# Another order of rows and loads, and T sums on GpSimd, in a pairwise product kernel

### What is the reference?

```python
row_idx, col_idx = np.triu_indices(16, k=1)
p = emb_inputs[:, row_idx]        # (2048, 120, 256)
q = emb_inputs[:, col_idx]
out = jnp.einsum('bpe,pef->bpf', p, weight) * q + bias
```

### What was edited?

The rows of pass 0 have 5, 1, 3 and 6 pairs instead of 5, 6, 1 and 3, those of pass 1 have 5, 3, 6 and 1 instead of 5, 6, 3 and 1. The table of loads has another order, other places and other turns, and `ROUND_LEFT` (turns left in a row when the next source is rounded) and `SUM_LEFT` (when the next row's T sums are made) follow. The last turn also ends a Strassen pair. The T sums of all rows but the first are made by GpSimd, at the end of its turn.

```diff
 PLAIN_TURN = (False, 2)
 ROW_PLANS = (
     (0, 1, (3, 8, 6, 4, 7), (PLAIN_TURN, PLAIN_TURN, (True, 1), (True, 1))),
-    (0, 0, (3, 8, 4, 6, 7, 5), ((True, 1), (True, 1), (True, 1), (True, 1))),
     (0, 3, (4,), (PLAIN_TURN,)),
     (0, 2, (3, 8, 4), (PLAIN_TURN, PLAIN_TURN, PLAIN_TURN)),
+    (0, 0, (3, 8, 4, 6, 7, 5), ((True, 1), (True, 1), (True, 1), (True, 1))),
     (1, 1, (3, 8, 4, 6, 7), ((True, 1), (True, 1), (True, 2))),
+    (1, 2, (3, 8, 4), (PLAIN_TURN, PLAIN_TURN, PLAIN_TURN)),
     (1, 0, (3, 8, 4, 6, 7, 5), ((True, 1), (True, 1), (True, 1), (True, 1))),
-    (1, 2, (3, 8, 4), (PLAIN_TURN, PLAIN_TURN, PLAIN_TURN)),
     (1, 3, (4,), (PLAIN_TURN,)),
 )
 ROWS = len(ROW_PLANS)
...
 
 
 FIELD_LOADS = (
-    (0, 3, 1, None), (0, 8, 2, None), (0, 0, 3, None), (0, 4, 4, None), (0, 6, 5, None),
-    (0, 7, 6, 1), (0, 5, 0, 4), (0, 2, 3, 5), (1, 1, 7, 6),
-    (1, 3, 6, 8), (1, 8, 5, 8), (1, 0, 3, 9), (1, 4, 0, 9), (1, 6, 1, 10), (1, 7, 2, 11),
-    (1, 5, 4, 13), (1, 2, 7, 15),
+    (0, 3, 1, None), (0, 8, 2, None), (0, 6, 3, None), (0, 4, 4, None), (0, 7, 5, None),
+    (0, 2, 6, 1), (0, 0, 0, 3), (1, 1, 6, 6), (0, 5, 7, 7), (1, 3, 0, 8),
+    (1, 8, 1, 10), (1, 4, 2, 10), (1, 6, 4, 11), (1, 2, 5, 12), (1, 7, 3, 12),
+    (1, 0, 6, 13), (1, 5, 7, 16),
 )
 PLACES = 8
 LEAD_WEIGHTS = 4
...
 
 
 
-ROUND_LEFT = {0: 2, 1: 3, 2: 0, 3: 1, 4: 2, 5: 3, 6: 1}
-SUM_LEFT = {0: (1, 0), 3: (1, 1), 4: (1, 0)}
+ROUND_LEFT = {0: 1, 1: 0, 2: 1, 3: 3, 4: 1, 5: 1, 6: 2}
+SUM_LEFT = {2: (1, 0), 3: (2, 1), 5: (1, 0)}
 
 
 def rounds_next(turn):
...
 
             def last_plain(turn):
 
-                pe.wait_ge(s_multiplied, 4 * len(STRASSEN))
-                if turn.k == 0:
-                    pe.wait_ge(x_lo_ready, TILES * (turn.row + 1))
+                b = turn.b
+                product_3(b)
+                pe.wait_ge(x_lo_ready, TILES * (turn.row + 1))
+                pe.wait_ge(s_multiplied, 4 * (len(STRASSEN) - 1))
                 for k, (half, piece) in enumerate(LAST_PIECES):
+                    if k == 1:
+                        product_4(b)
+                    if k == len(LAST_PIECES) - 1:
+                        pe.wait_ge(s_multiplied, 4 * len(STRASSEN))
                     pe.wait_ge(w_lo_ready, half.count + 1)
                     pe.wait_ge(multiplied, half.before.count + 1)
                     for c in range(CHUNKS):
...
                         round_row(turn.row + 1, 0)
                     if a is None and not splits_next(turn):
                         round_row(turn.row + 1, 1)
-                if not early and turn is not TURNS[-1]:
-                    add_plain_bias(turn.halves[0])
+                if not early:
+                    if turn is not TURNS[-1]:
+                        add_plain_bias(turn.halves[0])
                     if b:
                         add_c1_bias(b, turn.prior.h_c1)
                 if b:
...
                 pool.wait_ge(s_summed, 4 * s.n + 3)
                 nc.gpsimd.tensor_tensor(s34_raw[:, s.n % 2, 1], raw_of(s)[:, A12], s_raw[:, 1], ALU.subtract
                                         ).then_inc(s_summed, 1)
+
+            def sum_t(row, k, one, other):
+                n = TROWS.index(row)
+                pool.wait_ge(t_lo_ready[k], n)
+                nc.gpsimd.tensor_tensor(t_raw[:, k], one, other, ALU.subtract).then_inc(t_summed[k], 1)
+
+            def sum_t1_t3(row):
+
+                pool.wait_ge(x_hi_ready, TILES * (row + 1))
+                sum_t(row, T1, first(row)[:, 0, tile(1)], first(row)[:, 0, tile(0)])
+                sum_t(row, T3, first(row)[:, 1, tile(1)], first(row)[:, 0, tile(1)])
+
+            def sum_t2_t4(row):
+                n = TROWS.index(row)
+                pool.wait_ge(t_summed[T1], n + 1)
+                sum_t(row, T2, first(row)[:, 1, tile(1)], t_raw[:, T1])
+                pool.wait_ge(t_summed[T2], n + 1)
+                sum_t(row, T4, first(row)[:, 1, tile(0)], t_raw[:, T2])
 
             def low_a11(s):
                 pool.wait_ge(a11_hi_ready, s.n + 1)
...
                     low_a22(a)
                 if coming:
                     sum_s4(coming)
+                if sums_t1_t3(turn):
+                    sum_t1_t3(turn.row + 1)
+                if sums_t2_t4(turn):
+                    sum_t2_t4(turn.row + 1)
 
         @block.vector
         def _(dve):
...
                 nc.vector.tensor_tensor(t_split[:, LO, k], t_raw[:, k], t_split[:, HI, k].bitcast(F32), ALU.subtract
                                         ).then_inc(t_lo_ready[k], 1)
 
-            def sum_t(row, k, one, other):
-                n = TROWS.index(row)
-                if n > 0:
-                    dve.wait_ge(t_lo_ready[k], n)
+            def sum_t_row_0(k, one, other):
                 nc.vector.tensor_tensor(t_raw[:, k], one, other, ALU.subtract).then_inc(t_summed[k], 1)
-
-            def sum_t1_t3(row):
-
-                dve.wait_ge(x_hi_ready, TILES * (row + 1))
-                sum_t(row, T1, first(row)[:, 0, tile(1)], first(row)[:, 0, tile(0)])
-                sum_t(row, T3, first(row)[:, 1, tile(1)], first(row)[:, 0, tile(1)])
-
-            def sum_t2_t4(row):
-                n = TROWS.index(row)
-                dve.wait_ge(t_summed[T1], n + 1)
-                sum_t(row, T2, first(row)[:, 1, tile(1)], t_raw[:, T1])
-                dve.wait_ge(t_summed[T2], n + 1)
-                sum_t(row, T4, first(row)[:, 1, tile(0)], t_raw[:, T2])
 
             def free_stages(h):
 
...
                     low_row(turn.row + 1, 0)
                 if lowers_next(turn, 1) and not splits_next(turn) and not (lowers_both(turn) and has_t(turn.row)):
                     low_row(turn.row + 1, 1)
-                if sums_t1_t3(turn):
-                    sum_t1_t3(turn.row + 1)
-                if sums_t2_t4(turn) and not sums_t1_t3(turn):
-                    sum_t2_t4(turn.row + 1)
 
             def prepare_row_late(turn):
                 if lowers_next(turn, 1) and lowers_both(turn) and has_t(turn.row):
                     low_row(turn.row + 1, 1)
-                if sums_t2_t4(turn) and sums_t1_t3(turn):
-                    sum_t2_t4(turn.row + 1)
 
 
             nc.vector.memset(t_split[:, HI, 0].bitcast(F32), 0.0).then_inc(zeroed, 1)
...
             for t in range(TILES):
                 for c in range(CHUNKS):
                     low_row_0(t, c)
-            sum_t1_t3(0)
-            sum_t2_t4(0)
+            sum_t_row_0(T1, first(0)[:, 0, tile(1)], first(0)[:, 0, tile(0)])
+            sum_t_row_0(T3, first(0)[:, 1, tile(1)], first(0)[:, 0, tile(1)])
+            dve.wait_ge(t_summed[T1], 1)
+            sum_t_row_0(T2, first(0)[:, 1, tile(1)], t_raw[:, T1])
+            dve.wait_ge(t_summed[T2], 1)
+            sum_t_row_0(T4, first(0)[:, 1, tile(0)], t_raw[:, T2])
             for turn in TURNS:
                 a, b = turn.a, turn.b
                 early = len(turn.halves) <= 1
```

### What did one profiled run look like?

One profiled execution on the slowest core, in us unless ns is written; L12 is line 12 of the kernel. 1 busy time (PEld: TensorE's weight loads), 2 busy tenths in 40 slices (PEclk: granted clock), 3 DMA queues, 4 the chain that ended last, 5 costly groups with the idle time before them and its releaser, 6 DMA issues.

```text
span 192.7 us, 3252 instructions; the slowest of 8 cores (191.0 to 192.7 us)
## 1 busy us (share of the span) xinstructions
PE 168.8 (88%) x698; PEld 133.1 (69%) x698; DVE 135.1 (70%) x166; ACT 133.8 (69%) x224; POOL 97.0 (50%) x155
## 2 busy tenths in 40 slices
PE   6597837978979999999998998999719999998992
PEld 4375616766868888868865877887517888886882
DVE  1276706699997875685996899998724885859253
ACT  3435378259999786777767977399196687497463
POOL 0115617838668764213296998845618354224110
PEclk9999995899999999999999999999966999999999
DMA  4999999994999999999999999999964555556546
GB/s 68 270 265 321 333 360 321 374 339 173 209 267 316 316 290 418 234 293 338 322 334 325 327 337 374 386 327 286 378 278 165 218 218 218 219 214 244 202 175 260
DMA packets 14563, 54.49 MB, mean 283 GB/s; under 512 B 1744, under 2 KB 2000, under 8 KB 12496
## 3 DMA queue, kind: packets, MB, share of 16 engines
q1 hardware_dynamic: 11232, 38.82, 58.0%
q10 hardware_dynamic: 3312, 15.47, 26.2%
HBM read 22.82 MB, written 31.46 MB: 282 GB/s over the span
## 4 chain that ended last, share of the span: by engine, by line
PE 42%; DMA 20%; issue 11%; DVE 10%; ACT 8%; SPq 4%; POOL 2%; ACTq 1%; DVEq 0%; POOLq 0%
DMA fields<-xt 20%; PE parts L557 18%; PE sums L533 14%; PE parts L533 7%; DVE staged L1008 2%; ACT staged L750 2%; DVE t_raw L971 2%; DVE staged L1012 2%; DVE x_split L958 1%; PE parts L549 1%; ACT x_split L720 1%; SPq L430 1%; SPq L452 1%; DVE t_split L964 1%; SPq L434 1%
## 5 line engine op out<-in xcount | busy, mean ns | idle before, releaser
L533 PE MATMUL sums<-x_split,w_plain 128*128 128x512 f32 x264 | 67.4, 398 | 0.3 <-DVE staged L1008 0.3
L533 PEld LDWEIGHTS sums<-x_split,w_plain 128*128 128x128 f32 x264 | 50.9, 193 | 11.7 <-issue 0.7
L557 PE MATMUL parts<-t_split,w_strassen 128*128 128x512 f32 x156 | 45.0, 410 | 13.0 <-ACT parts L736 10.2
L873 POOL TENSOR_TENSOR w_plain<-raw,w_plain 128x256 fp32r<-128x256 f32 x34 | 28.9, 849 | 50.2 <-ACT w_plain L679 50.1
L750 ACT ACTIVATE staged<-staged,biases 128x1024 f32<-128x1024 f32 x32 | 36.7, 1151 | 19.4 <-DVE staged L1008 19.4
L557 PEld LDWEIGHTS parts<-t_split,w_strassen 128*128 128x128 f32 x156 | 29.5, 195 | 23.2 <-issue 17.7
L1012 DVE TENSOR_TENSOR staged<-parts,fields 128x512 f32<-128x512 f32 x52 | 34.6, 684 | 3.5 <-DMA fields<-xt 1.6
L1008 DVE TENSOR_TENSOR staged<-sums,fields 128x1024 f32<-128x1024 f32 x23 | 28.0, 1219 | 10.2 <-PE sums L533 10.0
L557 PE MATMUL parts<-x_split,w_strassen 128*128 128x512 f32 x117 | 31.8, 396 | 0.5 <-DVE staged L1008 0.5
L557 PEld LDWEIGHTS parts<-x_split,w_strassen 128*128 128x128 f32 x117 | 22.2, 191 | 5.8 <-issue 1.2
L533 PE MATMUL parts<-x_split,w_plain 128*128 128x512 f32 x96 | 23.4, 392 | 2.6 <-DVE staged L1008 1.2
(11 more groups left out here) (42 smaller groups left out, 170.6 us busy)
## 6 DMA issues: line engine op xcount, KB each, us to landing
out<-staged SPq DMA_DIRECT2D x58, 512.0 KB, 12.4
fields<-xt ACTq DMA_DIRECT2D x12, 1024.0 KB, 13.5
fields<-xt SPq DMA_DIRECT2D x4, 1024.0 KB, 20.5
raw<-wt ACTq DMA_DIRECT2D x11, 256.0 KB, 7.8
fields<-xt SPq DMA_DIRECT2D x4, 256.0 KB, 7.8
fields<-xt SPq DMA_DIRECT2D x2, 512.0 KB, 9.6
raw<-wt SPq DMA_DIRECT2D x4, 256.0 KB, 16.6
out<-staged SPq DMA_DIRECT2D x3, 256.0 KB, 2.7
```

The costliest lines, as they stand in the source:

```text
L533: mm = pe.matmul(bank, w_plain[:, w, m, PLAIN_BLOCK[m][c]], x_split[:, turn.row % 2, x, c, tile(t)], start=(c == 0 and w == HI and x == HI ...
L557: mm = pe.matmul(parts[:, bank], w_strassen[:, w, weights], samples(x), start=(opens and w == HI and x == HI), stop=(closes and w == LO), ...
L873: nc.gpsimd.tensor_tensor(w_plain[:, LO, half.m], raw_of(half.unit)[:, half.m::2], w_plain[:, HI, half.m].bitcast(F32), ALU.subtract).then ...
```

### What were the times without the change?

| | before |
|---|---|
| time, median of 3 runs | 194.17 us (194.03 to 201.99) |
| profiled execution: time / span of its slowest core | 194.22 / 192.7 us |
| TensorE busy | 168.8 us (88%), 698 matmuls |
| VectorE busy | 135.1 us (70%) |
| ScalarE busy | 133.8 us (69%) |
| GpSimd busy | 97.0 us (50%) |
| DMA | 54.49 MB, mean 283 GB/s |

### Faster or slower?

Run time went down by 2.8%.

| | before | after |
|---|---|---|
| time | 194.35 us | 189.24 us |
| ratio after / before, 95% interval | | 0.972 (0.966 to 0.978) |
| profiled execution: time / span | 194.22 / 192.7 us | 189.3 / 187.8 us |
| TensorE busy | 168.8 us | 168.2 us |
| VectorE busy | 135.1 us | 127.0 us |

The kernel became faster by 2.8% in the ratio, 5.1 us between the medians. Each kernel had one execution of four in a slower state of the chip (201.99 and 192.70 us), which the ratio leaves out.

The account below looks back on a forecast made before the run. TensorE was taken as the base load, 168.8 of 192.7 us busy, with its losses in a few stretches where loads of fields set the order. 194.2 - 5 - 5 + 1 + 0.5 = about 185.7 us, range 180.5 to 191.5.

Parts of the forecast that it names:

- The head: First 60 us: taking role 0 out of the head's loads and putting 6 third wins 5 of 10 us.
- The second pass: From 130 to 150 us: starting the load of the second pass's role 2 a turn ahead wins 5 of 7 us.
- GpSimd's T sums: 12 of 16 T sums leave VectorE for GpSimd, about 1.7 us each there; 1 us charged for later weights.
- The end: Last turn, now with a Strassen pair's three products and results: costs another 0.5 us.
- The strongest way not to be faster: Earlier loads push stores back and GpSimd's sums delay low weights, eating 8 of 10 us: 193 us; within 2%, 0.18.

### Why was the prediction right, and too high in its gain?

The prediction said 185.7 us within 180.5 to 191.5, and faster; the kernel took 189.24 us, from 194.35 us. The direction was right; the gain was 5.1 us, not 8.5.

**The main cause of the gain: fields are loaded before the engines stand in front of them.** This was forecast, and runs show it in both places. In the changed kernel with only the head's loads in the old order, VectorE waited 6.43 us for role 6 and TensorE 6.2 us for what came of it. The two cores whose clock stayed up (a mean of 0.96 or more) took 193.0 and 194.5 us, where the changed kernel's take 186.3 us and those of the kernel before 190.4 us. With only the load of the second pass's role 2 moved into the turn that rounds it, ScalarE waited 4.85 us for it, and four such cores took 193.6 us at the median.

**The head, the first 60 us: 5 of 10 us forecast, with a part of the wait left.** The prediction took the second row's source, role 0, out of the loads that ScalarE stood in front of, ahead of the copy of product 1. That happened: TensorE's wait for that copy there fell from 4.2 to 1.1 us. Role 4, still fourth, was waited for by VectorE for 4.5 us. At 60 us the changed kernel was 26 matmuls ahead on the slowest core, 5.8 us at 45 in 10 us. The term was right in size. The old head under the new rows costs more than it did under the old ones, since VectorE had waited only 1.57 us for role 6 in the kernel before; so the 7 to 8 us of that run are not the size of this term.

**The second pass: 5 of 7 us forecast.** The 10.55 us load left the chain that ended last. With the load put back, windows at a clock of 0.81 missed 3 us, and four cores at full clock took about 7 us more than the changed kernel's. The mechanism was right and the size is of that order. Little of it is seen in the measured gain, as a new hole lies behind it: from 120 to 160 us the changed kernel did 148 matmuls and the one before 145, and without the hole it is 166.

**What failed: the sum ended with these two terms, 1 us for GpSimd's sums and 0.5 us for the end, and had no term for what the new rows do to TensorE.** The new order puts both six-pair rows, which open with a Strassen pair, behind plain turns, and the new table has T2, one of the four sums of the source's quarters that such a row opens with, summed in the last of them. ScalarE waits 3.1 and 3.5 us for it, with two bias additions and the copy of product 1 behind that in its order; TensorE stands 2.2 us at each opening and then runs at a fallen clock (0.83 over the next 10 us). From 60 to 80 us the changed kernel did 65 matmuls on its slowest core where the one before did 90, so the first pass kept nothing of the head's gain there. With the T sums on VectorE and T2 and T4 summed one turn earlier the kernel took 183.8 us, and its cores' spans were 4.5 us shorter than with the sums on VectorE in the late place. That 4.5 us is larger than the 3.5 us by which the time was missed.

**A gain without a term, which was luck.** From 100 to 120 us every core of the changed kernel did 89 or 90 matmuls, those of the one before 77 to 79, about 2.7 us. There the five-pair row of the second pass opens, before behind plain turns, with 1.6 us of TensorE waiting for VectorE, and after behind a row of Strassen pairs, with none. The prediction named neither this border nor the two that became worse, and the two omissions partly cancel. No run tested it alone; it is read from the two traces.

**GpSimd's T sums: 1 us charged.** With the sums back on VectorE and all else as changed, cores at full clock took 185.3 us instead of 186.3. As the same kernel differs by 0.5 us from session to session, that is 0.5 to 1.5 us and fits the charge, though a sum took 1.30 us and not the 1.7 us estimated. It holds only for the place that the sums have here. With nothing but the sums moved, in the kernel before, the time rose from 199.1 to 204.7 us: there the four sums of a row stood in one turn, and TensorE waited 4.0 us for a low weight behind them, which is a part of the loss. The Trainium skill, GPSIMD Engine Reference, section "Specifications", says that GpSimd shares its memory interfaces with VectorE, with contention when VectorE reads two inputs from SBUF. The T sums of VectorE agree. In the kernel before they took 0.94 us at the median and up to 1.23 us, the long ones while GpSimd worked, and in both kernels 0.68 us near 12 us, while GpSimd stood idle.

**The end: 0.5 us charged.** From TensorE's last matmul to the end of the span it was 3.6 us before (189.1 to 192.7) and 4.1 us after (183.7 to 187.8): right.

**The strongest way not to be faster**, that earlier loads only push stores back and GpSimd's sums delay the weights, came true in a small part: TensorE waited 0.9 and 1.0 us for low weights just ahead of the two openings. The second of these is there with the sums early and on VectorE as well. No engine shows a wait for a store to free a staging slot.

### What carries over to other kernels?

When a change reorders stages, look at every new border between them, not only at the wait that the order is to cure: list, in each engine's own order, what stands behind the first instruction that waits there. An engine with 30% idle time can still be the one that holds up the path, if it waits in order for something that another engine makes late. Before work moves to an emptier engine, look at whether its result, or what stands behind it there, is wanted soon.

### What did the runs show that was not expected?

A single place in a table, two pairs of sums one turn earlier, was worth nearly as much (4.5 us of span, with the sums on VectorE) as the whole reordering had brought (5.1 us). Part of that is the clock: cores of that kernel had a mean granted clock of 0.97 to 1.0, undisturbed ones of the changed kernel 0.96 to 0.99, as an idle time of 2.2 us was followed by a window at 0.83.

In one session most cores, with every kernel, ran at a granted clock of 0.81 for a third of their span and more. The kernel before took 199.1 us there instead of 194.4, and the changed kernel with its T sums on VectorE 198.6 us instead of 188.4. That looks as if a kernel with fewer waits had more to lose, but the second one's cores had the lower mean clock (0.88 against 0.92 at the median). At like clocks in the later session, 0.83 to 0.88, the cores of the kernel before took 9 to 13 us more than undisturbed ones and those of the changed kernel 11 us more: no difference is shown.
